# A softmax bound applied as an activation bias instead of a third matmul, and routing weights prepared one expert earlier

## What was changed

Per query block, one maximum over the block's 512 squared query norms replaces the row. Added to the largest squared key norm, it goes through a one-column matmul with `negb` (now -1/64), which spreads it over 128 partitions; the copied column is the bias of every exp of the block. The third matmul of each chunk goes. In the expert part the weights' preparation becomes a function with two alternating buffers, called for the next expert between the up and the down matmuls of this one; the down matmuls use banks 0 to 3 instead of 4 to 7.

```diff
-                    v_op("tensor_scalar", mhsl, PS[mh_src[qb]][rsl, :], 0.5,
-                         SM0[rsl, 5:6], ALU.mult, ALU.add,
-                         wait=[(s_mm, vmm_q2)] + wmh)
-                    p.drain("vector")
+                    v_op("reduce_max", SM0[rsl, 6:7], PS[mbk][rsl, :], axis=AX,
+                         wait=[(s_mm, vmm_q2), (s_dv, v_mk)])
+                    p.drain("vector")
+                    v_op("tensor_tensor", SCF[rsl, 2048 + (qb % 2):2048 + (qb % 2) + 1],
+                         SM0[rsl, 6:7], SM0[rsl, 4:5], ALU.add,
+                         wait=p.use(f"mh{qb % 2}"))
+                    p.drain("vector")
+                    v_tot = s_dv.v
+                    mm(PS[mbk][:, 0:1], negb,
+                       SCF[rsl, 2048 + (qb % 2):2048 + (qb % 2) + 1],
+                       start=True, stop=True, tp=tp96, wait=[(s_dv, v_tot)])
+                    vm_mh = s_mm.v
+                    biascol = SM0[:, 8 + (qb % 2):9 + (qb % 2)]
+                    v_op("tensor_copy", biascol, PS[mbk][:, 0:1], wait=[(s_mm, vm_mh)])
+                    p.drain("vector")
...
-                           start=False, stop=False, tp=tp96)
-                        mm(sbank[:, :], negb, mhsl, start=False, stop=True, tp=tp96)
+                           start=False, stop=True, tp=tp96)
...
                             a_op("activation", out=pt, in_=sbank[:, :], func=AF.Exp,
-                                 wait=[(s_mm, vm)] + wpt)
+                                 bias=biascol, wait=[(s_mm, vm), (s_dv, v_mh)] + wpt)
...
+                def wts_prep(ee):
+                    par = ee % 2
+                    rowsl = SCB[0:1, 4096 * par:4096 * par + 2048]
+                    for l in range(NT):
+                        w7 = p.use("ps7") + ([(s_dv, v_wts)] if ee == 0 and l == 0 else [])
...
+                        p.on("tensor", tb, wait=w7, inc=s_mm, n=1)
+                        vm = s_mm.v
+                        v_op("tensor_copy", rowsl[0:1, 128 * l:128 * l + 128],
+                             PS[7][0:1, 0:128],
+                             wait=[(s_mm, vm)] + (p.use(f"wrow{par}") if l == 0 else []))
+                        p.release("ps7", s_dv)
...
+                    for qb in range(4):
+                        w7 = p.use("ps7")
+                        mm(PS[7][:, :], CONSTB[0:1, 0:128],
+                           rowsl[0:1, 512 * qb:512 * qb + 512], start=True, stop=True,
+                           wait=w7 + [(s_dv, v_wrow)])
...
             p.release("wb0", s_mm)
             p.release("wb1", s_mm)
+            if 0 <= e < ER - 1:
+                moe_state["wts_prep"](e + 1)
...
-                    bk = 4 + 2 * (lc % 2) + hf
+                    bk = 2 * (lc % 2) + hf
...
-    constb[:, 162:290] = -1.0 / 32.0
+    constb[:, 162:290] = -1.0 / 64.0
```

More of the change, by code:

```diff
@@ L830, in phase_mla @@
                 p.drain("vector")
-                v_op("tensor_scalar_mul", SM0[rsl, 5:6], SM0[rsl, 4:5], 0.5)
-                p.drain("vector")
                 v_mk = s_dv.v
@@ L860, in phase_mla @@
                 for qb in range(4):
-                    mhsl = SCF[rsl, 2048 + 512 * (qb % 2):2048 + 512 * (qb % 2) + 512]
-                    wmh = p.use(f"mh{qb % 2}")
-                    v_op("tensor_scalar", mhsl, PS[mh_src[qb]][rsl, :], 0.5,
-                         SM0[rsl, 5:6], ALU.mult, ALU.add,
-                         wait=[(s_mm, vmm_q2)] + wmh)
-                    p.drain("vector")
-                    p.release(f"ps{mh_src[qb]}", s_dv)
+                    mbk = mh_src[qb]
+                    v_op("reduce_max", SM0[rsl, 6:7], PS[mbk][rsl, :], axis=AX,
+                         wait=[(s_mm, vmm_q2), (s_dv, v_mk)])
+                    p.drain("vector")
+                    v_op("tensor_tensor", SCF[rsl, 2048 + (qb % 2):2048 + (qb % 2) + 1],
[10 more added lines that the diff above has]
+                    p.drain("vector")
+                    p.release(f"ps{mbk}", s_dv)
                     v_mh = s_dv.v
@@ L909, in phase_mla @@
                             a_op("activation", out=pt[:, jst:512],
-                                 in_=sbank[:, jst:512], func=AF.Exp,
-                                 wait=[(s_mm, vm)] + (wpt if jst == 0 else []))
+                                 in_=sbank[:, jst:512], func=AF.Exp, bias=biascol,
+                                 wait=[(s_mm, vm), (s_dv, v_mh)] + (wpt if jst == 0 else []))
                             va = s_ac.v
@@ L926, in phase_mla @@
                     p.release(f"pt{pslot}", s_mm)
-                    p.release(f"mh{qb % 2}", s_mm)
+                    p.release(f"mh{qb % 2}", s_ac)
                     vm_pv = s_mm.v
@@ L994, in phase_moe @@
         vmm0 = s_mm.v
+        bc_ready = {}
+        moe_state = {}
         v_op("memset", APx(PR, 7, [[128, 128], [8, 16], [1, 1]]), -1e30,
@@ L1089, in phase_moe @@
                 v_wts = s_dv.v
-            if e >= 0:
[L1093 to L1117, removed]
@@ L1118, in phase_moe, with tb @@
-            v_bc = s_dv.v
+                def wts_prep(ee):
[3 more added lines that the diff above has]
+                        w7 = p.use("ps7") + ([(s_dv, v_wts)] if ee == 0 and l == 0 else [])
+                        def tb(en, l=l, ee=ee):
+                            return en.transpose(PS[7][0:1, 0:128],
+                                                WTS[:, 8 * l + ee:8 * l + ee + 1],
+                                                IDENT[:, :])
+                        p.on("tensor", tb, wait=w7, inc=s_mm, n=1)
[5 more added lines that the diff above has]
+                    p.drain("vector")
+                    v_wrow = s_dv.v
+                    for qb in range(4):
[3 more added lines that the diff above has]
+                           wait=w7 + [(s_dv, v_wrow)])
+                        vm = s_mm.v
+                        dstb = (SCF[:, 512 * qb:512 * qb + 512] if par == 0 else
+                                SCB[:, 2048 + 512 * qb:2048 + 512 * qb + 512])
+                        v_op("tensor_copy", dstb, PS[7][:, :],
+                             wait=[(s_mm, vm)] + (p.use(f"bch{par}") if qb == 0 else []))
+                        p.release("ps7", s_dv)
+                    p.drain("vector")
+                    p.release(f"wrow{par}", s_dv)
+                    bc_ready[ee] = s_dv.v
@@ L1120, in phase_moe @@
+                moe_state["wts_prep"] = wts_prep
+                wts_prep(0)
+            if e >= 0:
+                v_bc = bc_ready[e]
+            else:
+                v_bc = 0
             pend = None
@@ L1147, in phase_moe @@
                             if e >= 0:
+                                bsl = (SCF[:, 512 * lb:512 * lb + 512] if e % 2 == 0
+                                       else SCB[:, 2048 + 512 * lb:2048 + 512 * lb + 512])
                                 v_op("tensor_tensor", SCA[:, 16896:17408],
-                                     PS[pbks[2 + lb2]][:, :],
-                                     SCF[:, 512 * lb:512 * lb + 512],
-                                     ALU.mult,
+                                     PS[pbks[2 + lb2]][:, :], bsl, ALU.mult,
                                      wait=[(s_mm, pvm), (s_dv, v_bc)] + p.use("up_s"))
@@ L1176, in phase_moe @@
                 if e >= 0:
+                    bsl = (SCF[:, 512 * lb:512 * lb + 512] if e % 2 == 0
+                           else SCB[:, 2048 + 512 * lb:2048 + 512 * lb + 512])
                     v_op("tensor_tensor", SCA[:, 16896:17408],
-                         PS[pbks[2 + lb2]][:, :], SCF[:, 512 * lb:512 * lb + 512],
-                         ALU.mult, wait=[(s_mm, pvm), (s_dv, v_bc)] + p.use("up_s"))
+                         PS[pbks[2 + lb2]][:, :], bsl, ALU.mult,
+                         wait=[(s_mm, pvm), (s_dv, v_bc)] + p.use("up_s"))
                 else:
@@ L1195, in phase_moe @@
             v_hp = s_dv.v
+            if e >= 0:
+                p.release(f"bch{e % 2}", s_dv)
             p.release("wb0", s_mm)
             p.release("wb1", s_mm)
+            if 0 <= e < ER - 1:
+                moe_state["wts_prep"](e + 1)
             if ei < ER:
```

## The computation

```python
# mla: 16 heads, 32 plain + 32 rotary features per head
scores = jnp.einsum('bqhd,bkhd->bhqk', qq, kk) * scale
scores = jnp.where(causal[None, None], scores, jnp.finfo(scores.dtype).min)
probs = jax.nn.softmax(scores, axis=-1)
y = jnp.einsum('bhqk,bkhd->bqhd', probs, v).reshape(B, S, H)
...
# moe: 7 experts, each token uses its best 2
wts = jnp.sum(jax.nn.one_hot(idx, ER, dtype=xt.dtype) * scores[..., None], axis=1)
g = jnp.einsum('th,ehi->tei', xt, Wg_r)
u = jnp.einsum('th,ehi->tei', xt, Wu_r)
hmid = silu(g) * u
combined = jnp.einsum('tei,eih,te->th', hmid, Wd_r, wts)
```

## Where the time went without the edit

| what | before |
|---|---|
| median time | 9648.7 us (2 runs, 9648.6 to 9648.8) |
| profiled execution: time | 9655.0 us |
| profiled execution: span of the slowest core | 9653.5 us |
| mean granted TensorE clock of that core | 0.697 |
| PE, DVE, ACT busy share of the span | 71%, 30%, 14% |
| chain that ended last, PE and DVE share | 69%, 12% |
| exps of the attention, all forms | 1280 |
| granted clock in 1500 to 2000 us, in the first attention | 0.50 |
| PE busy in that stretch of 500 us | 398.5 us |

### Its profile

How to read it: one execution, slowest core, us unless ns; L and a number is a source line. 1 busy time by engine, 2 the same in 40 slices (tenths; PEclk the granted TensorE clock), 3 DMA queues, 4 the chain that set the end, 5 groups by cost and what they waited for, 6 DMA issues and landing times.

```text
span 9653.5 us, 88683 instructions; the slowest of 8 cores (9622.5 to 9653.5 us)
## 1 busy us (share of the span) xinstructions
PE 6828.5 (71%) x23883; PEld 2338.7 (24%) x24216; DVE 2854.7 (30%) x6139; ACT 1389.2 (14%) x2584; POOL 112.1 (1%) x149
## 2 busy tenths in 40 slices
PE   2566448877788365998994746877778536899986
PEld 1222111111111122443442211111111112344433
DVE  2333341123211233333333533112221233333332
ACT  1222102211122010100110011211112110011000
POOL 0000000000000000000000000000000000000000
PEclk9565665555555677999997875555555568899998
DMA  4001210000000242222114120000000153111222
GB/s 97 5 14 16 61 40 3 3 3 11 3 3 3 60 98 35 32 40 36 27 27 96 24 74 2 3 3 3 11 3 3 32 110 53 27 27 27 44 36 70
DMA packets 386846, 304.59 MB, mean 32 GB/s; under 512 B 276833, under 2 KB 293217, under 8 KB 386402
## 3 DMA queue, kind: packets, MB, share of 16 engines
q0 software_dynamic: 74128, 145.30, 9.5%
q1 hardware_dynamic: 312274, 153.60, 6.4%
HBM read 284.50 MB, written 79.82 MB: 38 GB/s over the span
## 4 chain that ended last, share of the span: by engine, by line
PE 69%; DVE 12%; issue 6%; DMA 5%; ACT 4%; SPq 3%; DVEq 1%; ACTq 0%; POOL 0%; POOLq 0%
PE PS L206 68%; DVE SCF L211 5%; DVE SCB L211 2%; SPq L78 2%; DVE SM L211 2%; ACT SCB L216 1%; DMA d_xn<-SCF 1%; ACT SCA L216 1%; DMA SCB<-d_yraw 1%; DVE XNT L211 1%; PE PS L1097 1%; ACT SCF L216 1%; DVE SCA L211 1%; DVEq L73 1%; SPq L79 1%
## 5 line engine op out<-in xcount | busy, mean ns | idle before, releaser
L206 PE MATMUL PS<-XNT,WB 128*128 128x512 bf16 x9276 | 2087.5, 385 | 633.4 <-DVE XNT L211 489.5
L206 PE MATMUL PS<-XNT 32*128 32x512 bf16 x2560 | 1316.7, 616 | 226.0 <-DVE SCF L211 226.0
L206 PEld LDWEIGHTS PS<-XNT,WB 128*128 128x128 bf16 x9472 | 936.3, 99 | 1781.4 <-issue 701.6
L206 PE MATMUL PS<-WB,SCA 128*128 128x512 bf16 x4762 | 1085.3, 388 | 370.9 <-DMA SCA<-d_y 273.4
L206 PE MATMUL PS<-SCF,CONSTB 32*128 32x512 bf16 (+1 forms) x1792 | 1039.7, 623 | 378.3 <-DVE SCF L211 378.3
L216 ACT ACTIVATE SCF<-PS 128x512 bf16<-128x512 f32 (+3 forms) x1280 | 682.3, 533 | 2795.0 <-PE PS L206 2795.0
L206 PE MATMUL PS<-SCF,SCA 128*65 128x512 bf16 x1280 | 809.3, 632 | 58.5 <-DVE SCF L211 53.6
L211 DVE TENSOR_TENSOR SCF<-SCF,CONSTB 128x128 bf16<-128x128 bf16 x512 | 115.5, 226 | 2147.6 <-ACT SCF L216 2147.6
L216 ACT ACTIVATE SCA<-PS 128x512 bf16<-128x512 f32 x640 | 374.8, 595 | 2468.5 <-PE PS L206 2240.8
L206 PEld LDWEIGHTS PS<-WB,SCA 128*128 128x128 bf16 x4864 | 480.5, 100 | 967.1 <-issue 424.5
L211 DVE TENSOR_TENSOR R<-PS,R 128x512 f32<-128x512 f32 x640 | 442.8, 692 | 822.5 <-PE PS L206 822.5
(11 more groups left out here) (116 smaller groups left out, 2774.7 us busy)
## 6 DMA issues: line engine op xcount, KB each, us to landing
WB<-wg_r POOLq DMA_DIRECT2D x28, 1024.0 KB, 13.2
WB<-wu_r POOLq DMA_DIRECT2D x28, 1024.0 KB, 24.7
WB<-wd_r POOLq DMA_DIRECT2D x28, 1024.0 KB, 13.1
d_xn<-SCF SPq DMA_DIRECT2D x96, 256.0 KB, 2.1
sp_x<-R SPq DMA_DIRECT2D x8, 2048.0 KB, 17.2
R<-sp_x POOLq DMA_DIRECT2D x8, 2048.0 KB, 28.0
R<-x SPq DMA_DIRECT2D x4, 2048.0 KB
d_yraw<-SCF SPq DMA_DIRECT2D x128, 64.0 KB
```

The source lines that it names most:

```text
L206: return e.matmul(out_ap, lhsT, rhs, start=start, stop=stop, tile_position=tp)
```

## Expected

The prediction took TensorE, running without pause at a granted clock of 0.5, to bound the causal attention. It summed 9649 - 525 (third matmul) + 32 (exp) + 122 (tail) - 10 (preparation) = 9268 us, range 9150 to 9370.

## Timing with the edit

Faster: a run takes 4.0% less time than it did.

The changed kernel is faster: the ratio of its times to the times of the kernel before is 0.9595, with a 95% interval of 0.9529 to 0.966. On a base of 9648.7 us that is 9258 us (9194 to 9321).

The account below looks back on a forecast made before the run.

Parts of the forecast that it names:

- The third matmul's price: Causal attention inner loop: removing the third score-type matmul, 0.41 us of queue in each of 1280 chunks, saves 525 us.
- still fits, except in the first chunk of each block, 32 us back: Attention chunks: the 0.6 us exp fits beside the remaining 1.54 us; first chunks cost 0.25 us each, 128 times.
- the sum: Whole kernel: 9649 - 525 + 32 + 122 - 10 = 9268 us; faster by over 2% given 0.93.
- A serial tail of 0.95 us per block, 122 us: Attention block starts: TensorE waits for a tiny add and a one-column matmul with copy, 122 us added over 128 blocks.
- The add: Block start, behind the reduction: a tiny add of about 0.2 us with its drain.
- The one-column matmul with its copy: Block start, after the add: about 0.8 us, priced as the round trip of one small transpose and copy.
- The weight preparation is moved, not hidden; 10 us: Expert part: 20 us of preparation stays in TensorE's order, now between up and down; merged hand-overs gain 10 us.
- The way to the other side: Attention block starts: five steps costing 3.5 us instead of 0.95 add 326 us, giving 9594 us; within 2% given 0.06.
- the fast side: Attention: a granted clock above 0.5 would take off more than the sum has; no separate chance given.

## Afterwards

### Why the prediction was right, term by term

The main cause: in the attention TensorE's queue is the limit, and a 32x512 matmul holds it for 0.43 us at the granted clock of 0.51, the lower of its two levels (1.2 GHz). The third score matmul went from each of 1280 key chunks; the distance between the score pairs of two chunks fell from 1.954 to 1.528 us, and 1280 x 0.426 = 545 us went with it. The two attention stages together became 361 us shorter; new waits took the rest back. Putting such a matmul back on zeros, with the rest of the change kept, moved the chunk distance back to 1.96 us and the span from 9233 to 9723 us; with 128 columns instead of 512 the distance was 1.64 us. With the attention part changed alone the median span of a die went from 9649.0 to 9278.1 us, 371 us less. For the 0.43 us the Trainium skill has a figure as well: its page "TensorE: Matmul & The Clock Gate", section "Wait — 56ns, not 53.3ns?", gives 426.7 ns from start to start of matmuls of 512 columns at the lower clock level, and this trace agrees with 0.43 us.

- The third matmul's price, "1280 x 0.41 = 525 us, all of it on the path": right in kind, a little small; 1280 x 0.426 = 545 us. What made it right was to take the distance between starts and not the listed duration. The listed 629 ns times 1280 would have promised 805 us.
- The exp "still fits, except in the first chunk of each block, 32 us back": this term was sized too small. The waits of the value matmuls grew by 78 us (58.5 to 136.7 us over the run). 58 us of this stand ahead of a block's first value matmul, 0.45 us per block instead of 0.25: in three blocks of four it waits for the exp alone, in the first block of a head for exp and causal mask. Another 19 us stand at the block's end, where the last exp, the mask and the last value matmul follow each other; the wait there grew from 0.39 to 0.54 us. The second place was not in the sum, and neither was the exp's own growth from 0.60 to 0.69 us.
- "A serial tail of 0.95 us per block, 122 us" behind the reduction: measured 0.83 us against the start before (106 us). With the tail alone taken out, the changed kernel lost 113.5 us of span, 0.89 us per block. The total was right, its two pieces were not. The add, put at 0.2 us, delays the matmul behind it by 0.31 us (0.45 us from the reduction's end to the one-column matmul, against 0.14 us to the score matmul without the tail). The one-column matmul with its copy, put at the 0.80 us of a transpose and copy elsewhere, takes 0.58 us from its start to that of the score matmul. That the two errors cancel is luck.
- "The weight preparation is moved, not hidden; 10 us": the reading was right, the size was off. With the expert part changed alone the median span of a die went from 9636.4 to 9594.5 us, 42 us less; in the whole change the two expert parts lose 43 us. Preparation takes 20.05 us after and 20.20 us before. What changed is around it, per expert: the 1.05 us hand-over from the last residual addition is gone, because the gate matmuls now follow the down matmuls directly. They also run wholly at the higher clock level (110.67 us at a granted clock of 1.00, 112.62 us at 0.98 before, when they followed the 20 us of small round trips). That makes 3 of the 3.6 us between one expert's down matmuls and the next one's (194.35 to 190.73 us).
- The sum came out partly by luck. In the attention it had 525 - 32 - 122 = 371 us, measured 545 - 78 - 106 = 361 us: misses of +20, -46 and +16 us that cancel to -10. The expert part's 43 us instead of 10 add 33 us that nothing cancels, and 12 us lie in parts that the change leaves alone. So the span of core 2 fell by 414 us where the sum had 381; by the ratio of the times the kernel takes 9258 us where the sum had 9268.
- The way to the other side, a block start whose added steps cost 3.5 us, didn't come: the hand-overs between the steps of the tail took 0.11 to 0.16 us each. Nor did the fast side, a clock above 0.5: both attention stages ran at 0.51 before and after.

The windows in which the gate and up matmuls of one expert run, before (busy us of PE, PEld, DVE, ACT, POOL; granted clock, DMA share, GB/s at the end):

```profile
9215.12:9327.74 112.62, 112.09 (x503) 50.48 (x512) 34.22 (x61) 17.91 (x30) 0.00 (x0) 0.98 0.00 1
```

After:

```profile
8804.99:8915.66 110.67, 110.14 (x503) 50.00 (x511) 34.21 (x61) 17.91 (x30) 1.49 (x2) 1.00 0.12 20
```

The same matmuls take 1.95 us less, and the clock column shows 1.00 instead of 0.98. The remaining 0.6 us of this expert are 0.26 us of the down matmuls (56.89 to 56.63), 0.21 us of the wait behind the up matmuls (3.59 to 3.38) and 0.15 us of the preparation.

### What to carry to other kernels

Where one engine runs without a pause, price an instruction by the distance between starts in its steady loop, then ask what it was hiding: the waits at the first and last turn of the loop show up once it is gone. Work that can be made the same for a whole block (here by taking the maximum of a row of bounds) can go into the bias of an activation, but its preparation should not stand between two blocks: here it took back 0.89 us in each of 128 blocks, 114 us beside the 361 us that the attention kept. Moving serial work to another place in the same in-order queue hid none of it here (20.20 us per expert before, 20.05 after); the gain came from its edges.

### What the runs showed of the hardware that was not expected

An exp with a bias column takes 90 ns longer, at 512 columns as at 128. The groups by form before (busy us, mean ns, idle before):

```profile
L216 ACT ACTIVATE SCF<-PS 128x512 bf16<-128x512 f32 x896 | 535.0, 597 | 2255.7 <-PE PS L206 2255.7
...
L216 ACT ACTIVATE SCF<-PS 128x128 bf16<-128x128 f32 x128 | 35.5, 278 | 200.9 <-PE PS L206 200.9
```

After:

```profile
L216 ACT ACTIVATE SCF<-PS,SM 128x512 bf16<-128x512 f32 x896 | 615.2, 687 | 1956.6 <-PE PS L206 1956.6
...
L216 ACT ACTIVATE SCF<-PS,SM 128x128 bf16<-128x128 f32 x128 | 47.0, 367 | 135.4 <-DVE SCF L211 127.2 <-PE PS L206 8.2
```

597 to 687 ns at 512 columns, 278 to 367 ns at 128. With a column of constant zeros it was 687 ns too, so it is the operand, not its values or the wait for them. The Trainium skill has it: the page "ScalarE: Activation LUTs", section "What ACT_TABLE_LOAD costs", puts about 93 ns on each per-partition pointer operand, and the trace agrees. In the middle of a block it costs nothing here: ScalarE still stands idle 0.84 of every 1.52 us. At a block's two ends it is part of the new waits.

Where TensorE goes from a matmul on 32 rows to one on 128 rows or back, starts lie 0.56 us apart instead of 0.43. This is the loop of the changed kernel with a third matmul put back, with the weight loads (PEld):

```profile
2011.08 0.15 PEld L206 LDWEIGHTS PS<-SCF,CONSTB 32*128 32x128 bf16 x1 [0.28 <-issue]
2011.50 0.63 PE L206 MATMUL PS<-SCF,CONSTB 32*128 32x512 bf16 x1
2012.06 0.13 PEld L206 LDWEIGHTS PS<-SCF,SCA 128*65 128x65 bf16 x1 [0.84 <-issue]
2012.06 0.64 PE L206 MATMUL PS<-SCF,SCA 128*65 128x512 bf16 x1
...
2012.63 1.03 PE L206 MATMUL PS<-XNT 32*128 32x512 bf16 x2
```

The page "TensorEngine Tiling (Array Packing)" of the Trainium skill, section "Key Properties", says that a change of tiling mode drains the engine. By this trace it is 0.13 us at each of two changes per chunk, and the change left both in place. The weight loads show where this time may go: the third matmul's weights are loaded 0.42 us ahead of it, while other matmuls run, but those of the value matmul only as it starts, and that load lists 0.13 us. No run isolates the cause.
